# Layer norms by transposed token rows: the first norm and the pair ahead of the scan mixer

## The diff under test

The pair becomes one function, `norm_pair`, and the first norm is rewritten in the same form. Each 128 tokens are transposed on TensorE to token rows, with channels along the free axis; VectorE takes mean and variance by `bn_stats` and `bn_aggr`; ScalarE makes the scale of the 512 tokens by Ln and Exp on 4 columns and applies scale and shift in one pass for each 128 tokens, and TensorE transposes the rows back. The way back to SBUF is shared, odd chunks on VectorE and even ones on ScalarE by the loops' count. In the pair, the second norm takes its statistics from the first one's rows, GpSimd applies them, and gamma and beta come in with the last pass on ScalarE. In the first norm ScalarE writes the token rows straight to where the scatter reads them, and the logits are products of 8 columns. `layer_norm` loses its affine branch; its other calls stay as they were.

```diff
@@ -151,8 +151,7 @@
             layer_norm(nc, ps, m, m["x"], m["xn"], ahead=lin_pairs)
             linear_attention(nc, ps, m, lin, raw_pairs(raw, a))
             integer_ffn(nc, ps, m, raw, scan_pairs)
-        layer_norm(nc, ps, m, m["x"], m["xn"])
-        layer_norm(nc, ps, m, m["xn"], m["s"], norm)
+        norm_pair(nc, ps, m, m["x"], m["xn"], m["s"], norm)
         scan_mixer(nc, ps, m, scan)
         grouped_ffn(nc, ps, m, a)
         local = [local_weights(area, a, layer) for layer in range(DEPTH)]
@@ -248,7 +247,7 @@
     return vec.rearrange("(p o) -> p o", o=1)
 
 
-def layer_norm(nc, ps, m, src, dst, affine=None, ahead=(), clear=()):
+def layer_norm(nc, ps, m, src, dst, ahead=(), clear=()):
 
 
     S, W = STEPS, 4
...
-                        if affine is not None:
...
+                        dve.tensor_tensor(dst[:, cols(i, u, C, W)], xc[:, u], sd[:, u], ALU.mult).then_inc(*S["normed"].inc)
...
+def norm_pair(nc, ps, m, src, dst, dst2, gb):
+
+
+    S, R, W = STEPS, 2 * ROUNDS, 4
+    with ExitStack() as mem:
+        buf = on_chip(nc, mem)
+
+        rows, rows2 = buf("ln_rows", P, 3, W, P), buf("ln_rows2", P, 3, W, P)
+        st, mv = buf("ln_stats", P, 2, 2, W, 6), buf("ln_moments", P, 2, R, W, 2)
+        rs, shift = buf("ln_scale", P, 2, R, W), buf("ln_shift", P, R, W)
+
+        def tokens(c):
+            return slice(c * C, (c + 1) * C)
+
+        def out_free(c):
+            return S["normed" if c % 2 == 0 else "added"].at(0, c // 2)
+
+        with Stage(1, mean=R, squared=R, variance=R, logged=R, deviation=R, centered=R, scaled=R, copied=R, normed=R // 2,
+                   added=R // 2, m1=R, m2=R, m3=R, a1=R, a2=R, a3=R, g1=R), nc.Block() as block:
+            @block.tensor
+            def _(pe):
+                for n in range(R + 5):
+                    if n < R:
+                        if n >= 3:
+                            pe.wait_ge(*S["scaled"].at(0, n - 3))
+                        for t in range(W):
+                            mm = pe.transpose(ps[:, n % 3, t * P:(t + 1) * P], src[:, n * C + t * P:n * C + (t + 1) * P],
+                                              m["ident"][:])
+                        mm.then_inc(*S["mean"].inc)
+                    if 0 <= n - 2 < R:
+                        c = n - 2
+                        pe.wait_ge(*S["scaled"].at(0, c))
+                        if c >= 2:
+                            pe.wait_ge(*out_free(c - 2))
+                        for t in range(W):
+                            mm = pe.transpose(ps[:, 3 + c % 2, t * P:(t + 1) * P], rows[:, c % 3, t], m["ident"][:])
+                        mm.then_inc(*S["copied"].inc)
+                    if 0 <= n - 4 < R:
+                        c = n - 4
+                        pe.wait_ge(*S["g1"].at(0, c))
+                        if c >= 2:
+                            pe.wait_ge(*S["a3"].at(0, c - 2))
+                        for t in range(W):
+                            mm = pe.transpose(ps[:, 5 + c % 2, t * P:(t + 1) * P], rows2[:, c % 3, t], m["ident"][:])
+                        mm.then_inc(*S["m2"].inc)
+
+            @block.vector
+            def _(dve):
+                for n in range(R + 4):
+                    if n < R:
+                        dve.wait_ge(*S["mean"].at(0, n))
+                        for t in range(W):
+                            last = dve.bn_stats(st[:, 0, n % 2, t], ps[:, n % 3, t * P:(t + 1) * P])
+                        last.then_inc(*S["squared"].inc)
+                        dve.wait_ge(*S["squared"].at(0, n))
+                        for t in range(W):
+                            last = dve.bn_aggr(mv[:, 0, n, t], st[:, 0, n % 2, t])
+                        last.then_inc(*S["variance"].inc)
+                    if 0 <= n - 1 < R:
+                        c = n - 1
+                        dve.wait_ge(*S["deviation"].at(0, c))
+                        dve.scalar_tensor_tensor(shift[:, c], mv[:, 0, c, :, 0], -1.0, rs[:, 0, c], ALU.mult, ALU.mult)\
+                            .then_inc(*S["centered"].inc)
+                    if 0 <= n - 2 < R:
+                        c = n - 2
+                        dve.wait_ge(*S["scaled"].at(0, c))
+                        for t in range(W):
+                            last = dve.bn_stats(st[:, 1, c % 2, t], rows[:, c % 3, t])
+                        last.then_inc(*S["m3"].inc)
+                        dve.wait_ge(*S["m3"].at(0, c))
+                        for t in range(W):
+                            last = dve.bn_aggr(mv[:, 1, c, t], st[:, 1, c % 2, t])
+                        last.then_inc(*S["m1"].inc)
+                    if n % 2 == 0 and 0 <= n - 3 < R:
+                        c = n - 3
+                        dve.wait_ge(*S["copied"].at(0, c))
+                        dve.tensor_copy(dst[:, tokens(c)], ps[:, 3 + c % 2]).then_inc(*S["added"].inc)
+
+            @block.scalar
+            def _(act):
+                act.preload_act_table_set("natural_log_exp_and_others")
+                for n in range(R + 6):
+                    if n < R:
+                        act.wait_ge(*S["variance"].at(0, n))
+                        act.activation(rs[:, 0, n], mv[:, 0, n, :, 1], ACT.Ln, bias=m["eps"][:, 0:1]).then_inc(*S["logged"].inc)
+                        act.wait_ge(*S["logged"].at(0, n))
+                        act.activation(rs[:, 0, n], rs[:, 0, n], ACT.Exp, scale=-0.5).then_inc(*S["deviation"].inc)
+                    if 0 <= n - 1 < R:
+                        c = n - 1
+                        act.wait_ge(*S["centered"].at(0, c))
+                        if c >= 3:
+                            act.wait_ge(*S["copied"].at(0, c - 3))
+                            act.wait_ge(*S["g1"].at(0, c - 3))
+                        for t in range(W):
+                            last = act.activation(rows[:, c % 3, t], ps[:, c % 3, t * P:(t + 1) * P], ACT.Identity,
+                                                  scale=rs[:, 0, c, t:t + 1], bias=shift[:, c, t:t + 1])
+                        last.then_inc(*S["scaled"].inc)
+                    if 0 <= n - 2 < R:
+                        c = n - 2
+                        act.wait_ge(*S["m1"].at(0, c))
+                        act.activation(rs[:, 1, c], mv[:, 1, c, :, 1], ACT.Ln, bias=m["eps"][:, 0:1]).then_inc(*S["a1"].inc)
+                        act.wait_ge(*S["a1"].at(0, c))
+                        act.activation(rs[:, 1, c], rs[:, 1, c], ACT.Exp, scale=-0.5).then_inc(*S["a2"].inc)
+                    if n % 2 == 1 and 0 <= n - 3 < R:
+                        c = n - 3
+                        act.wait_ge(*S["copied"].at(0, c))
+                        act.activation(dst[:, tokens(c)], ps[:, 3 + c % 2], ACT.Copy).then_inc(*S["normed"].inc)
+                    if 0 <= n - 5 < R:
+                        c = n - 5
+                        act.wait_ge(*S["m2"].at(0, c))
+                        act.activation(dst2[:, tokens(c)], ps[:, 5 + c % 2], ACT.Identity, scale=gb[:, 0:1], bias=gb[:, 1:2])\
+                            .then_inc(*S["a3"].inc)
+
+            @block.gpsimd
+            def _(pool):
+                for c in range(R):
+                    pool.wait_ge(*S["a2"].at(0, c))
+                    if c >= 3:
+                        pool.wait_ge(*S["m2"].at(0, c - 3))
+                    for t in range(W):
+                        last = pool.tensor_scalar(rows2[:, c % 3, t], rows[:, c % 3, t], mv[:, 1, c, t, 0:1],
+                                                  rs[:, 1, c, t:t + 1], ALU.subtract, ALU.mult)
+                    last.then_inc(*S["g1"].inc)
@@ -421,14 +536,15 @@
 def first_norm(nc, ps, m, a, r, w, rows, sorted_x):
...
+    S, R, W = STEPS, ROUNDS * 2, 4
...
+        st, mv = buf("ln_stats", P, 2, W, 6), buf("ln_moments", P, R, W, 2)
+        rs, shift = buf("ln_scale", P, R, W), buf("ln_shift", P, R, W)
+        sw, sb, zeros = buf("switch_w", P, EXPERTS), buf("switch_b", P, EXPERTS), buf("zero_rows", P, 8, P)
...
+        early = [(sw[:], a["L0_ffn_switch_w"]), (sb[:], a["L0_ffn_switch_b"].partition_broadcast(P))]
...
         def tokens(c):
...
+        def out_done(c):
+            return S["normed" if c % 2 == 0 else "added"].at(0, c // 2)
+
+        with Stage(1, mean=R, squared=R, variance=R, logged=R, deviation=R, centered=R, scaled=R, copied=R, normed=R // 2,
+                   added=R // 2, turned=R, v1=R), nc.Block() as block:
             @block.gpsimd
             def _(pool):
...
             @block.tensor
             def _(pe):
...
+                for n in range(R + 4):
+                    if n < R:
+                        pe.wait_ge(S[f"x{n // 2}"].sem, 16)
+                        if n >= 3:
+                            pe.wait_ge(*S["scaled"].at(0, n - 3))
+                        for t in range(W):
+                            mm = pe.transpose(ps[:, n % 3, t * P:(t + 1) * P], m["x"][:, n * C + t * P:n * C + (t + 1) * P],
+                                              m["ident"][:])
```

(86 more changed lines are left out.)

## The program it belongs to

```python
def _layernorm(x, axis=-1, eps=1e-05):
    m = jnp.mean(x, axis=axis, keepdims=True)
    v = jnp.var(x, axis=axis, keepdims=True)
    return (x - m) / jnp.sqrt(v + eps)
...
x = L0_attn_x
xn = _layernorm(x, axis=-1)
s = _L0_attn_ref(xn, ...)            # latent attention
g = _silu(_L0_ffn_ref(xn, ...))      # each token goes to one of 8 experts
x = x + s * g
...                                  # layer 1: linear attention, integer FFN
xn = _layernorm(x, axis=-1)
s = _L2_attn_ref(xn, ...)            # begins with a second norm of xn, times ln_gamma, plus ln_beta
g = _silu(_L2_ffn_ref(xn, ...))      # grouped FFN, reads xn itself
x = x + s * g
...                                  # layer 3: convolution mixer, local attention with a GELU FFN
# in _L0_ffn_ref: logits = t @ switch_w + switch_b
```

## The kernel as it stood

| what | value |
|---|---|
| median of 3 runs | 3130.24 us (3124.16 to 3334.51) |
| profiled execution: its own time, its span | 3113.36 us, 3111.6 us |
| PE, DVE, ACT, POOL busy, share of the span | 92%, 68%, 67%, 33% |
| last logits of the first norm start | 69.4 us |
| first and last centring of the pair's first norm start | 1007.9 us, 1037.2 us |
| first and last centring of the pair's second norm start | 1046.7 us, 1081.2 us |

### Profiler output for the unedited kernel

How to read it: one execution, slowest core, us unless ns; L and a number is a source line. 1 busy time by engine, 2 the same in 40 slices (tenths; PEclk the granted TensorE clock), 3 DMA queues, 4 the chain that set the end, 5 groups by cost and what they waited for, 6 DMA issues and landing times. The chain is left out here.

```text
span 3111.6 us, 64366 instructions
## 1 busy us (share of the span) xinstructions
PE 2867.9 (92%) x19916; PEld 1800.0 (58%) x19916; DVE 2120.9 (68%) x3260; ACT 2077.8 (67%) x5545; POOL 1022.5 (33%) x1164
## 2 busy tenths in 40 slices
PE   6899999997999799778799999998989999999899
PEld 3577896763744234435466666665435666666543
DVE  4666555666844689657688878885437878888656
ACT  4466565667733744263388888886858888888686
POOL 0233343330000033110255555552225555555321
PEclk9899998999999999889899999998999999999999
DMA  4200220000000000220000000000000000000000
GB/s 137 75 20 21 59 66 18 20 17 12 1 15 1 0 1 1 55 31 0 26 2 0 0 0 0 0 0 19 1 8 2 0 0 0 0 0 0 1 21 34
DMA packets 82988, 51.48 MB, mean 17 GB/s; under 512 B 28848, under 2 KB 75568, under 8 KB 82864
## 3 DMA queue, kind: packets, MB, share of 16 engines
q1 hardware_dynamic: 78768, 41.56, 4.8%
q0 software_dynamic: 4096, 8.40, 0.9%
HBM read 31.59 MB, written 18.35 MB: 16 GB/s over the span
## 5 line engine op out<-in xcount | busy, mean ns | idle before, releaser
L1887 PE MATMUL banks<-weights,hf 128*128 128x512 f32 x768 | 436.8, 652 | 23.9 <-POOL hf L346 11.3
L2015 ACT ACTIVATE probs<-banks,minus_max,rnorm 128x128 f32<-128x128 f32 x1024 | 455.2, 465 | 3.1 <-DVE minus_max L2100 3.1
L1925 POOL TENSOR_TENSOR qk_cross<-qk_raw,rope_scaled 128x512 f32<-128x512 f32 x256 | 326.2, 1275 | 50.8 <-DVE minus_max L2100 33.3
L2080 DVE COPY probs_t<-banks 128x512 f32<-128x512 f32 x256 | 175.9, 687 | 134.6 <-PE banks L1865 134.0
L2015 ACT ACTIVATION_READ_ACCUMULATOR probs<-banks,minus_max,rnorm 128x1 f32 x1024 | 217.9, 213 | 0.0
L1935 POOL TENSOR_TENSOR qk_rot<-qk_rot,rnorm 128x512 f32<-128x512 f32 x128 | 133.6, 1044 | 256.4 <-DVE qk_rot L2133 244.0
L718 ACT ACTIVATE probs<-banks,minus_max 128x128 f32<-128x128 f32 (+1 forms) x512 | 208.3, 426 | 14.0 <-DVE minus_max L757 12.0
L2096 DVE TENSOR_REDUCE minus_raw<-banks 128x8 f32<-128x1024 f32 x128 | 156.8, 1225 | 55.5 <-PE banks L1852 32.4
L1879 PE MATMUL banks<-v_tok,probs_t 128*64 128x64 f32 x3072 | 174.6, 228 | 8.8 <-DVE probs_t L2080 3.8
L1879 PEld LDWEIGHTS banks<-v_tok,probs_t 128*64 128x64 f32 x3072 | 139.2, 137 | 71.4 <-issue 42.5
L2114 DVE TENSOR_REDUCE sumsq<-qk_sq 128x16 f32<-128x1024 f32 x128 | 154.8, 1209 | 27.0 <-issue 19.9
(11 more groups left out here) (343 smaller groups left out, 7126.4 us busy)
## 6 DMA issues: line engine op xcount, KB each, us to landing
sorted_x<-zero_rows SPq DMA_DIRECT2D x10, 512.0 KB, 6.3
rows_in<-sorted_x SPq DMA_DIRECT2D x18, 256.0 KB, 3.1
sorted_y<-rows_out SPq DMA_DIRECT2D x18, 256.0 KB, 2.4
x_res<-in_x SPq DMA_DIRECT2D x8, 512.0 KB, 6.6
out_x<-x_res SPq DMA_DIRECT2D x16, 256.0 KB, 2.0
w1b<-in_L_ffn_w SPq DMA_DIRECT2D x8, 256.0 KB, 4.5
s_branch<-in_L_ffn_w SPq DMA_DIRECT2D x8, 256.0 KB, 6.5
w1g<-in_L_ffn_W SPq DMA_DIRECT2D x8, 256.0 KB, 3.0
```

Source lines behind the costliest of these rows:

```text
L1887: pe.matmul(ps[:, misc(k, j)], hf[:, n // 2 % 2, 0, n % 2 * P:(n % 2 + 1) * P], wqkv[:, w:w + QW], start=True, stop=True).then_inc(*S[name ...
L1925: return pool.tensor_tensor(by_half(tw[:, n, at]), by_half(qk[:, n, at])[:, :, ::-1, :], tab[:, n, 2 * w + 1].rearrange("p (a d) -> p a d" ...
L2015: last = act.activation(pr[:, k % 2, head], ps[:, 2 * (k % 2) + par, c * P:(c + 1) * P], ACT.Exp, scale=rn[:, k % 4, head:head + 1], bias= ...
L2080: dve.tensor_copy(pt[:, h], ps[:, 4]).then_inc(*S["turned_sb"].inc)
```

## On the chip

The kernel needs nearly the same time, 0.38% less.

The changed kernel takes 3116.96 us (median of 11 runs, 3112.52 to 3121.33) against 3130.24 us before: a ratio of 0.9962, with a 95% interval of 0.9953 to 0.9971. By the ratio that is 12 us less, 9 to 15 by the interval; two slow executions of the kernel before (3334.51 and 9518.29 us) are left out of it.

The account below looks back on a forecast made before the run. It took ScalarE and VectorE (2.7 and 2.6 us a chunk) to bound the first norm and VectorE (4.25 us) the pair; about 6 us saved in each, about 12 us of 3130, gave 3118 us, range 3100 to 3133.

Parts of the forecast that it names:

- The sum: Whole kernel: savings of about 6 us in the first norm and 6 us in the pair, about 12 us of 3130, 0.4%.
- The pair's term: Two norms fused into one pipeline: 76 us against 82 before, a saving of 6 us.
- The first norm was to fall from 3.0 to about 2.7 us a chunk: First norm: VectorE about 2.6 us, ScalarE 2.7 us a chunk against 3.0 before; 16 x 0.35, about 6 us saved.
- The pair was to take 16 x 4.25 us on VectorE: Fused pair: VectorE about 4.25 us a chunk, ScalarE about 3.9; 68 us plus about 8 us filling and draining.
- GpSimd's share: Fused pair: GpSimd's work was taken as hidden and given no time in the sum.
- The strongest way to end slower: Pair: handoffs through in-order queues stretch a chunk to 6 us, the pair takes 104 us, the kernel about 3150 us.

## Review

### Why the prediction's time was right and both its terms were not

**The sum.** About 12 us less was forecast, 3118 us, and 3116.96 us came out. That the time agrees is luck. The main cause of the outcome is the pair: with the pair alone changed the kernel took 3103.9 us against 3129.3 us, ratio 0.9924 (0.9907 to 0.9940). Against it stands the first norm: changed alone, the kernel took 3136.8 us, ratio 1.0032 (1.0021 to 1.0043). The forecast had 6 us gained from each. The pair's term was too small by 14 us (by the traces) to 18 us (with the pair alone changed), the first norm's had the wrong sign (some 10 us lost), and the two errors cancelled.

**The first norm was to fall from 3.0 to about 2.7 us a chunk of 512 tokens, bound by VectorE and ScalarE.** This step failed. Logits come every 3.24 us after and came every 2.64 us before; the last starts at 77.6 us, not at 69.4. The 3.0 us are the pace of the old norm's centrings, its first step, and not of its logits, so even 2.7 us a chunk, from the first logits at 29.0 us, would have left the last ones at 69.5 us, an estimate: no gain. The prediction dropped TensorE from the sum as soon as the full products on the constant matrix were gone. But each 128 tokens now need four weight loads by the records, one for each transpose and two for the narrow product, and weight loads are busy 9.0 of 10 us in the middle of the norm. The narrow products, 8 columns wide, took 27.4 us in 128 records, 0.214 us each, more than the 18.5 us (0.144 each) of the 136-wide products before. With three quarters of the narrow records left out, logits came every 2.40 us and the kernel took 3101.8 us, so TensorE's queue was the limit. The other two engines were overpriced: by their groups of rows VectorE needs 14.2 + 6.1 + 5.5 + 3.0 + 2.1 = 30.9 us, 1.9 us a chunk against 2.6 forecast, and ScalarE 23.9 + 4.8 + 4.8 + 3.3 = 36.8 us, 2.3 us against 2.7.

**TensorE got no price in the new form, and at the clock that it ran at it needed one.** With the first norm alone changed, the rows grant 0.50 (1.2 GHz) in it, though TensorE is busy 9.4 of 10 us. Transposes take 421 ns instead of 273, weight loads 333 instead of 190. One 512-column product more per chunk, 20.4 us of useless work, brought the clock to 1.00 (2.4 GHz), took 21.5 us off the other products and left the last logits where they were (77.3 us). By the starts of its blocks in that run, where the clock was whole, four transposes took 0.44 us, four more 0.44 us and the eight narrow records 0.81 us: about 1.7 us a chunk without the added product, an estimate, against 0.89 + 0.85 + 1.57 = 3.3 us in the whole change. By this estimate TensorE could have been left out of the sum at the upper clock. A narrow record took 4.8 / 40 = 0.12 us there (45 to 60 us), little less than the 0.144 us of one of 136 columns before. The Trainium skill, "TensorE: Matmul & The Clock Gate", section "Part 1: The HAM clock gate", says that the lower clock is the default and that activity releases it. The two levels here agree; but with TensorE busy 9.4 of 10 us the rows stay at the lower one, and there the measurement decides. What brings the clock up is not settled by these runs: the pair has no long products either, only transposes of 128 columns, and in it the clock read 1.00 with TensorE busy 5.4 of 10 us (stretches below). The Trainium skill, "Trainium Kernel Development and Optimization", section "Performance Expectations", calls matmul busy time a bad measure of closeness to the roofline. TensorE's 9.4 of 10 us busy at half the clock agrees.

**The block behind it.** Between the last logits and the routing lies a short block of weight products: 5.9 us before, 8.1 us after. The forecast left it out. Its products too run at the lower clock after (401 ns each against 276 before); that this is all of the 2 us was not shown: with the old first norm and the new pair it took 7.3 us.

**The pair was to take 16 x 4.25 us on VectorE and 8 us of filling and draining, 76 us.** It took 61.2 us, against 81.1 us before, so the direction was right and the term mis-sized. VectorE's price was wrong: a statistic lasts 284 ns and an aggregation 157 ns, near the 0.29 and 0.18 forecast, but in a row of four they overlap: 64 take 14.2 us and 6.1 us, 0.22 and 0.095 us each. VectorE needs 14.2 + 13.8 + 6.1 + 6.1 + 2.1 + 5.3 = 47.6 us, 2.98 us a chunk, and does not bind. ScalarE's four passes overlap alike, 0.372 us each against a duration of 0.452 (0.465 forecast). That one pipeline over both norms, in place of two behind each other, brings the gain fits the traces; no run fused the norms without the transposed rows, so what share each of the two has was not shown.

**GpSimd's share was to be hidden.** By the trace it hardly is. Stretches of after in the pair (length, then busy time and records of PE, PEld, DVE, ACT and POOL, granted clock, DMA share, GB/s):

```profile
1050.00:1060.00 10.00, 5.40 (x41) 4.12 (x40) 8.81 (x57) 9.81 (x31) 9.94 (x14) 1.00 0.01 2
1060.00:1070.00 10.00, 6.69 (x39) 5.49 (x37) 7.82 (x51) 9.08 (x29) 9.93 (x13) 0.83 0.01 2
```

POOL is busy 9.9 of 10 us and ACT 9.1 to 9.8. 64 GpSimd passes of 797 ns make 50.1 us, 3.13 us a chunk, in the 52.4 us from the first one's start at 1035.6 us to the last one's end. So it is GpSimd, closely followed by ScalarE, that seems to hold the pair at 61 us; no run took work off GpSimd, so this is argued, not shown.

**The strongest way to end slower** was that handoffs in the pair stretch a chunk to 6 us. They did not: the whole pair took 61.2 us, 3.8 us a chunk with filling and draining. The loss came from the first norm, by another mechanism.

### What to carry to other kernels

Don't price a narrow product by its columns: here 8 columns cost 0.12 us a record at the upper clock, and 136 columns 0.144 us; at the lower clock the weight loads of the 8-column products were busy 29.0 us, as long as the products themselves (27.4 us). When long products give way to short ones, price TensorE at both clock levels before leaving it out, and look at the durations of its records rather than its busy share. A change of several parts whose net agrees with the forecast is not yet explained; running each part alone showed here that one part should have been left out (3103.9 us instead of 3117.0).

### What was not expected of the hardware

The granted clock reads 1.00 in after up to 110 us while the durations are those of the lower level (421 and 333 ns); the same code in the kernel with the first norm alone reads 0.50. Here the durations decide.

A GpSimd pass over 128 columns, subtract and multiply by two per-partition values, takes 797 ns, with VectorE nearly idle as well (794 to 796 ns from 1083 to 1090 us, where VectorE is busy 0.02 us), whereas 512 columns of multiply and add took 772 ns in the last feed-forward. What sets them apart was not tested.
